# First norm of pairs 4 to 15 made turned on VectorE, from a turned copy of x

## What was changed

- A second input `x_turned` holds x with the features on the partitions, made by the host beside the other rearranged inputs.
- For pairs 4 to 15, VectorE makes `h1T` itself: it multiplies the turned x by the reciprocal deviation of each row and adds the shift, two operations of 128 x 448 numbers, with both norms spread over all partitions. ScalarE's norm and copy and TensorE's four transposes of these pairs are gone.
- The norms are made as before (one row of a batch per partition), for pair s+4 in step s; they are stored to device memory (448 words) at the end of the step and read back in the next step as one row, broadcast to 128 partitions.
- Statistics are taken from a further load of x, for pair s+5 in step s.
- The order inside a step changes: TensorE does the query product ahead of the output of the self-attention and half of the cross output ahead of the transposes of `h2`; VectorE turns (rope) the queries ahead of the first residual; ScalarE copies the second half of z ahead of the second norm; GpSimd adds the bias to `x1` first, and its half of the rope ahead of the powers of the second norm.

```diff
@@ -114,6 +115,10 @@
         xs = sb("xs", [T, 2, G, DX])
         h1 = sb("h1", [T, G, D])
         h1T = sb("h1T", [P, HALF, G, T])
+        xn = sb("xn", [T, 2, G, D])
+        xT = sb("xT", [P, 2, HALF, GT])
+        rsnm = sb("rsnm", [T, 2, 2, G])
+        norms = sb("norms", [P, 2, 2, GT])
         tq = sb("tq", [P, 2, HALF, GT])
         tk = sb("tk", [P, 2, HALF, GT])
         qr = sb("qr", [P, HALF, G, T])
...
@@ -161,9 +166,10 @@
 
         ve = [sb(f"ve{n}", [T, G]) for n in range(3)]
         nmean = [sb(f"nmean{n}", [T, G]) for n in range(3)]
-        rs = {(n, k): sb(f"rs{n}{k}", [T, G]) for n in range(2) for k in range(2)}
-        nm = {(n, k): sb(f"nm{n}{k}", [T, G]) for n in range(2) for k in range(2)}
+        rs = {(1, k): sb(f"rs1{k}", [T, G]) for k in range(2)}
+        nm = {(1, k): sb(f"nm1{k}", [T, G]) for k in range(2)}
         for k in range(2):
+            rs[0, k], nm[0, k] = rsnm[:, k, 0], rsnm[:, k, 1]
             rs[2, k], nm[2, k] = row[:, k, :, C_RSTD], row[:, k, :, C_SHIFT]
 
         frac = sb("frac", [TP, 2, E])
...
@@ -259,6 +270,13 @@
 
 
 
+        def h1T_made(eng, p):
+
+            if isinstance(p, int) and p < 4:
+                eng.wait_ge(a_h1T, p + 1)
+            else:
+                eng.wait_ge(d_h1T, p - 3)
+
         def live(p):
             return not isinstance(p, int) or 0 <= p < NP
 
...
@@ -270,10 +288,10 @@
 
             for s in range(0, 2):
                 step(s, s % 2, s // 2)
-            with eng.Fori(1, NP // 2 - 2) as i:
+            with eng.Fori(1, NP // 2 - 3) as i:
                 for k in range(2):
                     step(i * 2 + k, k, i)
-            for s in range(NP - 4, NP - 2):
+            for s in range(NP - 6, NP - 2):
                 step(s, s % 2, s // 2)
 
         def table(tab, first, n, engine, most):
...
@@ -298,6 +316,28 @@
                 sp.dma_start(xs[:, slot, :, E:], x_rows[bass.ds(p * GT, GT), :].rearrange("(g t) d -> t g d", g=G)
                              ).then_inc(l_x[slot], 16)
 
+            def load_stats_x(p, slot):
+                if not isinstance(p, int) or p >= 5:
+                    wait(sp, d_st[0], p - 1)
+                sp.dma_start(xn[:, slot], x_rows[bass.ds(p * GT, GT), :].rearrange("(g t) d -> t g d", g=G)
+                             ).then_inc(l_xn[slot], 16)
+
+            def load_turned_x(p, slot):
+                wait(sp, d_h1T, p - 5)
+                sp.dma_start(xT[:, slot].rearrange("p c n -> p (c n)"), x_turned[bass.ds(p * P, P), :]
+                             ).then_inc(l_xT[slot], 16)
+
+            def store_norms(p, slot):
+                sp.wait_ge(g_rs[0], p + 1)
+                with nc.allow_non_contiguous_dma(reason="448 words, to be read back as one row"):
+                    sp.dma_start(row_norms[slot:slot + 1, :].rearrange("o (v g t) -> t (o v) g", v=2, g=G), rsnm[:, slot]
+                                 ).then_inc(s_norms[slot], 16)
+
+            def spread_norms(slot, stored):
+                sp.wait_ge(s_norms[slot], stored)
+                sp.dma_start(norms[:, slot].rearrange("p v n -> p (v n)"), row_norms[slot:slot + 1, :].to_broadcast([P, 2 * GT])
+                             ).then_inc(l_norms[slot], 16)
+
             def load_ctx(p, slot):
                 wait(sp, pe_z, (p - 1) * HALF)
                 sp.dma_start(cx[:, slot].rearrange("p g c -> p (g c)"), ctxs[bass.ds(p * P, P), :]
...
@@ -311,10 +351,18 @@
                                  ).then_inc(l_rows[j % HELD], 16)
 
             def step(s, k, half):
-                if live(s + 1):
-                    load_ctx(s + 1, 1 - k)
+                turned_pair = not isinstance(s, int) or s > 0
+                load_ctx(s + 1, 1 - k)
+                if live(s + 4):
+                    load_turned_x(s + 4, k)
+                if live(s + 5):
+                    load_stats_x(s + 5, 1 - k)
+                if live(s + 3) and turned_pair:
+                    spread_norms(1 - k, (half + k) * 16)
                 if live(s + 3):
                     load_x(s + 3, 1 - k)
+                if live(s + 4):
+                    store_norms(s + 4, k)
                 if isinstance(s, int) and s == 0:
                     sp.dma_start(wexp[:, :], w_expert).then_inc(l_wexp, 16)
                     sp.dma_start(bexp[:, :], b_expert).then_inc(l_bexp, 16)
...
@@ -363,7 +413,7 @@
             def first_product(p, n):
 
                 ps, ready, used = ((ps_q, pe_q, d_tq), (ps_k, pe_k, d_tk))[n]
-                wait(pe, a_h1T, p + 1)
+                h1T_made(pe, p)
                 wait(pe, used, p)
                 for c in range(HALF):
                     m = pe.matmul(ps[:, c], wself[:, n, c], h1T[:, c].rearrange("p g t -> p (g t)"), start=True, stop=True)
...
@@ -407,7 +457,7 @@
 
             def cross_transposes(p):
                 wait(pe, a_h2, p + 1)
-                if live(p + 1):
+                if isinstance(p, int) and p < 3:
                     wait(pe, a_h1T, p + 2)
                 for c in range(HALF):
                     for g in range(G):
...
@@ -568,20 +618,22 @@
                 cross_scores(s, k, half, 0)
                 cross_scores(s, k, half, 1)
                 first_probs_T(s + 1)
-                if live(s + 2):
+                if isinstance(s, int) and s < 2:
                     first_transposes(s + 2)
-                cross_probs_T(s, 0)
-                first_y(s + 1)
-                if live(s + 2):
+                    cross_probs_T(s, 0)
+                    first_y(s + 1)
                     first_product(s + 2, 0)
+                else:
+                    cross_probs_T(s, 0)
+                    first_product(s + 2, 0)
+                    first_y(s + 1)
                 cross_probs_T(s, 1)
-                if live(s + 2):
-                    first_product(s + 2, 1)
+                first_product(s + 2, 1)
                 cross_z(s, k)
-                if live(s + 2):
-                    first_v(s + 2)
+                first_v(s + 2)
+                cross_out(s, (0,))
                 cross_transposes(s + 1)
-                cross_out(s)
+                cross_out(s, (1,))
 
             def step_before_last(s, k, half):
                 cross_queries(s)
...
@@ -782,12 +834,13 @@
 
             def step(s, k, half):
                 queries(s)
-                if live(s + 2):
+                if isinstance(s, int) and s < 2:
+                    act.wait_ge(l_x[k], 32)
                     norm(s + 2, 0, k, h1, lambda g: xs[:, k, g, E:], a_h1, pe_h1T)
                 first_probs(s + 1)
                 cross_probs(s, 0)
                 evacuate(p1T[:, :, :], ps_pT, pe_pT, s + 2, pe_y, s + 1, a_pT)
-                if live(s + 2):
+                if isinstance(s, int) and s < 2:
                     evacuate(h1T[:, :, :, :], ps_T, pe_h1T, s + 3, pe_v, s + 2, a_h1T)
                 cross_probs(s, 1)
                 if live(s - 1):
...
@@ -795,10 +848,9 @@
                 for g in range(G):
                     probs_turned(s, g)
                 values_turned(s, 0)
+                values_turned(s, 1)
                 norm(s + 1, 1, 1 - k, h2, lambda g: x1[:, 1 - k, g, E:], a_h2, pe_h2T)
-                values_turned(s, 1)
-                if live(s + 2):
-                    values(s + 2, k)
+                values(s + 2, k)
                 evacuate(h2T[:, :, :, :], ps_T, pe_h2T, s + 2, pe_qt, (s + 1) * HALF, a_h2T)
 
             def step_before_last(s, k, half):
...
@@ -883,8 +935,23 @@
                 a.then_inc(d_mv[n], 1)
 
             def first_norm(p, slot, n):
-                dve.wait_ge(l_x[slot], n)
-                norm_sums(p, 0, lambda g: xs[:, slot, g, E:])
+
+                if isinstance(p, int) and p < 3:
+                    dve.wait_ge(l_x[slot], n)
+                    norm_sums(p, 0, lambda g: xs[:, slot, g, E:])
+                else:
+                    dve.wait_ge(l_xn[slot], n)
+                    norm_sums(p, 0, lambda g: xn[:, slot, g])
+
+            def normed_turned(p, slot, loaded):
+                dve.wait_ge(l_norms[slot], loaded)
+                dve.wait_ge(l_xT[slot], loaded)
+                dve.tensor_tensor(xT[:, slot], xT[:, slot],
+                                  norms[:, slot, 0:1].to_broadcast([P, HALF, GT]), ALU.mult).then_inc(d_scaledT, 1)
+                dve.wait_ge(d_scaledT, p - 3)
+                wait(dve, pe_v, p)
+                dve.tensor_tensor(h1T.rearrange("p c g t -> p c (g t)"), xT[:, slot],
+                                  norms[:, slot, 1:2].to_broadcast([P, HALF, GT]), ALU.add).then_inc(d_h1T, 1)
 
             def centred_router():
 
...
@@ -1144,24 +1212,24 @@
                 cross_min(s, 1)
                 if live(s - 1):
                     route_key(s - 1)
-                if ends_early:
-                    early_tiles()
-                first_residual(s + 1, 1 - k)
+                rotate(s + 2, 0)
+                first_residual(s + 1, 1 - k, (half + k + 1) * 16)
```

(77 more changed lines are left out.)

## What the kernel has to compute

```python
def _layernorm(x, eps=1e-05):
    return (x - mean(x)) / sqrt(var(x) + eps)
x = x + self_attention(_layernorm(x), w_q, w_k, w_v)   # heads' products, rope over 256, causal softmax
x = x + cross_attention(ctx, ctx, _layernorm(x), Wk, Wv, bv, Wq, bq, Wo, bo)
x = x + ffn(_layernorm(x), router_w, router_b, expert_w, expert_b)   # top 1 of 8 experts
```

## Where the time went without the edit

| what | value |
|---|---|
| median of 3 runs | 316.39 us (315.57 to 316.48) |
| the profiled execution: its own time | 316.54 us |
| the profiled execution: its span | 314.7 us |
| TensorE (PE) busy | 292.0 us, 93% |
| VectorE (DVE) busy | 229.2 us, 73% |
| GpSimd (POOL) busy | 185.1 us, 59% |
| ScalarE (ACT) busy | 181.6 us, 58% |
| mean granted TensorE clock | 0.978 of full speed |

### Its profile

The page is one execution under the profiler, slowest core; times in us unless marked ns, Lnnn a source line. Parts: engine busy times, 40 slices in busy tenths (PEclk is TensorE's granted clock), DMA queues, the critical chain, the costliest instruction groups (busy, mean ns, idle before and its releaser), DMA issues.

```text
span 314.7 us, 7204 instructions
## 1 busy us (share of the span) xinstructions
PE 292.0 (93%) x1850; PEld 253.3 (80%) x1850; DVE 229.2 (73%) x850; ACT 181.6 (58%) x577; POOL 185.1 (59%) x351
## 2 busy tenths in 40 slices
PE   8998999999999999999999999999999999699910
PEld 8886989898989898898989898989887687478810
DVE  2573778787878788888878797878886767857630
ACT  2536566657575665666666647566557557267700
POOL 2422354566657575755756665747575665777772
PEclk9999999999999999999999999999999999979985
DMA  7854494443526252525344352615173061487220
GB/s 249 308 178 189 130 424 129 178 133 140 184 88 222 57 204 59 198 59 198 82 174 122 149 167 104 216 62 209 33 209 139 27 200 40 132 280 243 84 85 13
DMA packets 16279, 47.96 MB, mean 152 GB/s; under 512 B 2711, under 2 KB 11015, under 8 KB 13952
## 3 DMA queue, kind: packets, MB, share of 16 engines
q1 hardware_dynamic: 12464, 38.19, 35.8%
q0 software_dynamic: 3504, 8.96, 8.2%
q10 hardware_dynamic: 288, 0.54, 0.5%
HBM read 38.73 MB, written 9.38 MB: 153 GB/s over the span
## 4 chain that ended last, share of the span: by engine, by line
PE 83%; DMA 4%; issue 4%; POOL 2%; ACT 2%; DVE 2%; POOLq 1%; SPq 0%; DVEq 0%; ACTq 0%
PE bank L437 12%; PE bank L454 12%; PE bank L472 9%; PE bank L425 8%; PE bank L369 7%; PE bank L381 5%; PE bank L391 4%; PE bank L405 4%; PE bank L550 4%; PE bank L444 3%; PE bank L360 2%; PE bank L625 2%; DMA out<-eo,eid 2%; PE bank L414 2%; POOL out L1336 2%
## 5 line engine op out<-in xcount | busy, mean ns | idle before, releaser
L1288 POOL TENSOR_SCALAR ve<-mv 112x2 f32<-112x2 f32 x48 | 10.8, 226 | 73.6 <-DVE mv L882 73.6
L1321 POOL DMA_INDIRECT routed_rows<-rowx,pos x32 | 31.9, 998 | 20.8 <-issue 17.7
L437 PE MATMUL bank<-cx,qt 128*112 128x375 f32 x128 | 43.1, 479 | 0.0
L1336 POOL DMA_INDIRECT out<-eo,eid x35 | 35.6, 1018 | 12.0 <-issue 7.1
L454 PEld LDWEIGHTS bank<-xpT,cx 128*128 128x128 f32 x336 | 39.7, 192 | 0.0
L454 PE MATMUL bank<-xpT,cx 128*128 128x112 f32 x336 | 39.6, 274 | 0.0
L550 PE MATMUL bank<-wexp,ehT 128*128 x140 | 37.1, 392 | 0.3 <-ACT ehT L729 0.3
L437 PEld LDWEIGHTS bank<-cx,qt 128*112 128x112 f32 x128 | 21.3, 177 | 13.4 <-ACT qt L775 0.2
L472 PE MATMUL bank<-wvo,zT 128*112 128x264 f32 x128 | 31.3, 386 | 0.0
L369 PE MATMUL bank<-h1T,wself 128*128 128x224 f32 x128 | 29.4, 355 | 0.3 <-ACT h1T L693 0.3
L775 ACT ACTIVATE qt<-bank,bqk 128x224 f32<-128x224 f32 x32 | 14.3, 448 | 26.1 <-PE bank L425 26.1
(11 more groups left out here) (146 smaller groups left out, 699.2 us busy)
## 6 DMA issues: line engine op xcount, KB each, us to landing
cx<-in_ctxs SPq DMA_DIRECT2D x16, 1518.0 KB, 6.4
er_rows<-routed_rows SPq DMA_DIRECT2D x35, 130.0 KB, 2.8
xs<-in_x SPq DMA_DIRECT2D x16, 224.0 KB, 2.7
wexp<-in_w_expert SPq DMA_DIRECT2D x1, 2048.0 KB, 8.6
routed_rows<-padt POOLq DMA_DIRECT2D x2, 520.0 KB, 5.3
bexp<-in_b_expert SPq DMA_DIRECT2D x1, 1024.0 KB, 10.6
wfold<-in_w_fold SPq DMA_DIRECT2D x1, 768.0 KB, 6.7
out<-eo,eid POOLq DMA_INDIRECT x35, 2.6
```

Of the source, the lines that this page charges most:

```text
L437: m = pe.matmul(ps_xs[g], qt[:, c, g], cx[:, slot, g, NAT + c * S:NAT + (c + 1) * S], start=(c == 1), stop=(c == 0))
L1321: pool.indirect_dma_start(out=scratch, out_offset=bass.IndirectOffsetOnAxis(ap=pos[:, slot, g:g + 1].bitcast(U32), axis=0), in_=row[:, slo ...
L1336: pool.indirect_dma_start(out=out_rows, out_offset=bass.IndirectOffsetOnAxis(ap=eid[:, k:k + 1], axis=0), in_=eo[:, k], in_offset=None, bo ...
```

## Expected

TensorE set the time before; the chain through the second norm was expected to set the step after, outweighing the saved transposes. About +0.2 us over 12 steps gave +2 us, hence 318.3 us, range 310 to 324.

## Measured

New time over old: 1.1109, so slower.

The kernel became slower: 351.07 us (median of 4, 347.05 to 352.10) beside 315.98 us before, a ratio of 1.1109 with a 95% interval of 1.1062 to 1.1156. The time lies outside the stated range of 310 to 324 us.

The account below looks back on a forecast made before the run.

Parts of the forecast that it names:

- the one on the DMA traffic: DMA queues: traffic and the spread norms are a step ahead and should hide; no time was given for them.
- The prediction's sum: Whole kernel: 12 steps times about +0.2 us, giving +2 us.
- 0.48 us saved a step: TensorE: dropping four transposes saves 0.48 us a step, 5.8 us over 12 steps, about 310.6 us if nothing else limits.
- the chain through the second norm: Self-attention output to next step's queries: almost no slack, sets the step about 0.2 to 0.4 us above 14.6 us.
- The wait at the cross probabilities: TensorE, cross probabilities' transposes: the removed transposes covered their exponential, so some 0.15 us a step returns as a wait.
- the residual of the self-attention: VectorE, second-norm chain: the rope now comes before this residual, making it some 0.2 us later.
- the lower bound of 1.2 to 2.9 us a step: VectorE: two added 128x448 operations cost 1.2 to 2.9 us a step, on top of 12.1 us busy.

## Looking back

### Why the prediction was wrong

**The step that failed was the one on the DMA traffic.** It said that the traffic and the spread norms are a step ahead and should hide. It gave the store and the spreading no price, and said nothing of pieces. The norms of a pair were stored as 448 pieces of 4 bytes, and this store took 9.1 us to land, longer than the 6.4 us in which 1.5 MB of context landed before. With it in each step, the load of the context took 14.0 us. The transfer that spread the norms, issued behind the store, took another 8.6 us, and VectorE waited 32.7 us for the norms in all.

**The main cause of the slowdown is this store.** Added alone to the kernel before, with nobody reading it, it made 345.71 us of 315.23 (ratio 1.0989, interval 1.0925 to 1.1053; the fastest run 340.81 us). In the changed kernel the same words in 112 pieces of 16 bytes gave 328.32 us instead of 351.07, and the store landed in 1.4 us. With store and spreading left out it was 322.95 us. Issuing the spreading earlier, without its wait for the store, left 347.9 us, inside the 347.05 to 352.10 us of the changed kernel, so the length of the round trip by itself is not the matter. The 16-byte store and the earlier spreading were run once each. Whether the number of the pieces or their size sets the price, no run separates: the 16-byte store changed both.

The Trainium skill's page "DMA: Bandwidth & Descriptors", section "Specifications", puts 512 B as the smallest transfer at line rate, and says that below it the DMA engine reads, modifies and writes. The trace agrees in direction, with 9.1 us for 1.8 KB in 4-byte pieces; but 16-byte pieces, also below that size, took 1.4 us for a quarter of the pieces, where a quarter of 9.1 would be 2.3, so the measured price goes by more than that size; what in the engine makes the 4-byte pieces so slow, no run here shows.

**A second size was missed with it, the expert weights.** 3 MB are loaded just behind the first store, and the first spreading landed only after 16.1 us; that step took 25.97 us instead of 14.63. It takes both: with weights and context issued elsewhere the step took 15.42 us, with the weights in place and the round trip left out also 15.42, and with the weights in place and the store in 16-byte pieces 20.99.

**The clock added to both.** After each of five long waits of TensorE (2.26 to 8.36 us) the next group of 8 matmuls took 4.32 to 5.34 us instead of 2.52; the granted clock of these stretches was 0.50 once and 0.62 four times, so mostly at the lower of its two levels, 1.2 instead of 2.4 GHz. Over the five steps that is 10.4 us. The prediction's sum has no term for the clock.

**The cost of the rest was sized too low, and its chain was only partly the right one.** The prediction said that of 0.48 us saved a step nothing stays and that a step becomes 0.2 to 0.4 us longer, because the chain through the second norm sets it; its sum took the low end, +2 us over 12 steps. With the round trip left out the kernel was 7.3 us slower than before, and the 12 steps took 14.93 us instead of 14.65, 0.28 us longer. The wait at the cross probabilities was said to be 0.15 us a step; TensorE's matmuls waited there 2.2 us in 5 waits over the run, beside 0.8 in 2 before, so that term was about right. What TensorE's weight loads waited for most was named too small: the residual of the self-attention, behind VectorE's rope of 1.2 us, was said to come 0.2 us later, and they waited 8.0 us for it over the run; in step 1 the product with the context waited 0.98 us. In steps 0 and 1 the new order cost 2.4 us, which the prediction left out altogether: with VectorE's rope back behind the residual, and GpSimd's half of the rope behind its powers, these steps took what they took before.

**VectorE came out cheaper than feared.** Its two operations took 0.62 us each, the lower bound of 1.2 to 2.9 us a step, and its rope of keys fell from 1.49 to 0.69 us, with GpSimd no longer at work on the bias beside it. So its busy time a step hardly grew, 12.1 to 12.2 us. Its order of work is tight all the same: with the rope and GpSimd's half of it put back as before, the kernel without the round trip became 5 us slower, not faster.

**What stays open:** how the 7.3 us that are left without the round trip divide. 2.4 us are the order in steps 0 and 1. Steps 2 to 9, which run in a loop, took 14.86 to 15.42 us, while steps 10 to 13, with the same new order but written out one by one, took 14.66 us at most, as before; why, no run shows. No run took VectorE's two operations out while keeping the order, and the best order wasn't looked for. Nor was the 16-byte store tried together with the expert weights issued elsewhere.

### What to carry to other kernels

Count the pieces of a transfer, not only its bytes: here a store of 1.8 KB in 4-byte pieces slowed the loads beside it, and cost the kernel 25 us or more even where nobody waited for its own landing. Where a small result has to change its layout through memory, try storing it in the order in which it lies in each partition, and letting the reader's access pattern do the rest. A wait on a transfer in the middle of a tight step can also cost the clock of what follows, as in five steps here, because a late VectorE means a late bank for TensorE.

### What the runs showed of the hardware

- 448 pieces of 4 bytes from 112 partitions to device memory landed after 9.1 us (7.1 us with the context's load issued 7.7 us ahead of them), 112 pieces of 16 bytes after 1.4 us: a fourth of the pieces, less than a sixth of the time.
- The pieces slow what stands beside them on SyncE's queue, and GpSimd's queue too: with the store alone added, 1.5 MB took 13.0 us instead of 6.4, and GpSimd's scatter of routed rows 4.0 us instead of 2.7. The packets of SyncE's queue took 57.9% of the DMA engines' time instead of 35.8%, with 38.22 MB instead of 38.19.
- A DMA issued earlier landed hardly sooner beside the same packets: 13.6 us from issue instead of 8.6.
- After waits of TensorE of 2.26 to 8.36 us the next 8 matmuls took 4.32 to 5.34 us instead of 2.52; in the stretches of these groups the granted clock was 0.50 once and 0.62 four times.
- An addition of 224 columns on VectorE with both operands in SBUF took 0.75 us (1.49 for two) while GpSimd added the bias, and 0.35 us (0.69 for two) while GpSimd did only operations of two columns.
